# Router logits of a four-layer kernel: the router weights as the stationary operand, turned back by small transposes

## The diff under test

For each quarter the 24 logit matmuls (4 tiles x 2 halves of the contraction x 3 passes, tokens stationary, 8 columns moving) become 6 with the router weights stationary and 512 tokens moving, which give the logits as [8, 512] in `tr[0]`. ScalarE copies that to SBUF (`lgT`), and a new TensorE stage LGT turns it back by four transposes of [8, 128] into `tr[1]`, where VectorE reads it as before. The first step of the routing on VectorE and ScalarE moves from ROUTE0 to LGT, one expert step behind the logits. In the opening LGT stands behind HID of quarter 1 on TensorE, and on VectorE the whole routing of quarter 0 moves behind it. ROUTE0 of quarters 1, 2 and 3 (and TURN1 of 3) comes one step or one place earlier.

```diff
@@ -1081,6 +1081,7 @@
         shift = sb("shift2", [P, 2, NT])
         xr = sb("xr", [P, QT, C])
         lg1 = sb("lg1", [P, QT, E1])
+        lgT = sb("lgT", [E1, QN])
         red = sb("red", [P, QT])
         p1 = sb("p1", [P, QT, E1])
         top = sb("top", [P, QT, E1])
@@ -1121,6 +1122,7 @@
         dve_c, act_c = sem("dve_c2"), sem("act_c2")
         stored = sem("stored")
         topped = sem("topped")
+        lgT_ps, lgT_sb = sem("lgT_ps"), sem("lgT_sb")
         x2_low, w1_low = sem("x2_low"), sem("w1_low")
         mul_ok, hi_ok, lo_ok = sem("mul_ok"), sem("hi_ok"), sem("lo_ok")
         whi_ok, wlo_ok, hlo_ok, r1_ok = sem("whi_ok"), sem("wlo_ok"), sem("hlo_ok"), sem("r1_ok")
@@ -1138,37 +1140,38 @@
 
 
         (ADD, STAT0, SCALE0_OF, NORM, TURN, LIN0, LIN1, SIG0, SIG1, Y0_LAST, SCAN0, SCAN1, HID, STAT1, SCALE1_OF,
-         SCALE1, TURN1, ROUTE0, ROUTE1, ROUTE2, SHARE, XNORM0, XNORM1, DONE, STAT2, SCALE2_OF, NORM2) = range(27)
+         SCALE1, TURN1, ROUTE0, ROUTE1, ROUTE2, SHARE, XNORM0, XNORM1, DONE, STAT2, SCALE2_OF, NORM2, LGT) = range(28)
 
         opening = {
             "pe": ((Y0_LAST, 0), (Y0_LAST, 1), (TURN, 0), (Y0_LAST, 2), (LIN0, 0), (TURN, 1), (LIN1, 0),
                     (Y0_LAST, 3), (LIN0, 1), (HID, 0), (LIN1, 1), (TURN, 2), (LIN0, 2), (TURN1, 0), (LIN1, 2),
-                    (ROUTE0, 0), (HID, 1),),
+                    (ROUTE0, 0), (HID, 1), (LGT, 0),),
             "dve": ((ADD, 0), (STAT0, 0), (ADD, 1), (NORM, 0), (STAT0, 1), (TURN, 0), (ADD, 2), (NORM, 1),
                     (STAT0, 2), (TURN, 1), (SCAN0, 0), (NORM, 2), (SCAN1, 0), (ADD, 3), (HID, 0), (STAT1, 0),
-                    (TURN, 2), (SCALE1, 0), (SCAN0, 1), (TURN1, 0), (SCAN1, 1), (STAT0, 3), (ROUTE0, 0), (ROUTE1, 0),
-                    (ROUTE2, 0), (HID, 1),),
+                    (TURN, 2), (SCALE1, 0), (SCAN0, 1), (TURN1, 0), (SCAN1, 1), (STAT0, 3), (HID, 1), (LGT, 0), (ROUTE1, 0),
+                    (ROUTE2, 0),),
             "act": ((NORM, 0), (TURN, 0), (NORM, 1), (LIN0, 0), (TURN, 1), (LIN1, 0), (NORM, 2), (LIN0, 1),
-                    (TURN, 2), (LIN1, 1), (SCALE1, 0), (LIN0, 2), (TURN1, 0), (LIN1, 2), (ROUTE0, 0),),
+                    (TURN, 2), (LIN1, 1), (SCALE1, 0), (LIN0, 2), (TURN1, 0), (LIN1, 2), (ROUTE0, 0), (LGT, 0),),
             "pool": ((SCALE0_OF, 0), (SCALE0_OF, 1), (SIG0, 0), (SCALE0_OF, 2), (SIG1, 0), (SIG0, 1), (SCALE1_OF, 0),
                     (SIG1, 1), (SIG0, 2), (SIG1, 2), (SCALE0_OF, 3),),
         }
         beside = {0: ((SHARE, 0), (STAT1, 1)), 1: ((SCALE1_OF, 1), (XNORM0, 0), (NORM, 3)),
-                  2: ((SCALE1, 1), (SCAN1, 2), (TURN1, 1), (SCAN0, 2)), 3: ((XNORM1, 0),), 4: ((ROUTE0, 1),),
+                  2: ((SCALE1, 1), (SCAN1, 2), (TURN1, 1), (SCAN0, 2)), 3: ((XNORM1, 0), (ROUTE0, 1)), 4: ((LGT, 1),),
                   5: ((HID, 2), (ROUTE1, 1), (XNORM0, 1)), 6: ((ROUTE2, 1), (XNORM1, 1)),
                   7: ((SHARE, 1), (STAT1, 2)), 8: ((SCALE1_OF, 2), (TURN, 3)),
                   9: ((SCALE1, 2), (DONE, 0), (LIN0, 3), (SIG0, 3)), 10: ((XNORM0, 2), (TURN1, 2), (STAT2, 0)),
-                  11: ((LIN1, 3), (SIG1, 3), (SCALE2_OF, 0)), 12: ((ROUTE0, 2), (SCAN0, 3)),
+                  11: ((ROUTE0, 2), (LIN1, 3), (SIG1, 3), (SCALE2_OF, 0)), 12: ((LGT, 2), (SCAN0, 3)),
                   13: ((ROUTE1, 2), (NORM2, 0)), 14: ((ROUTE2, 2), (XNORM1, 2)), 15: ((SHARE, 2), (SCAN1, 3)),
                   16: ((HID, 3),), 17: ((STAT1, 3),), 18: ((DONE, 1), (SCALE1_OF, 3)), 19: ((STAT2, 1),),
-                  20: ((SCALE2_OF, 1), (SCALE1, 3)), 21: ((NORM2, 1), (XNORM0, 3)), 22: ((TURN1, 3),),
-                  23: ((ROUTE0, 3),), 24: ((ROUTE1, 3), (XNORM1, 3)), 25: ((ROUTE2, 3),), 26: ((SHARE, 3),),
+                  20: ((SCALE2_OF, 1), (SCALE1, 3)), 21: ((TURN1, 3), (NORM2, 1), (XNORM0, 3)), 22: ((ROUTE0, 3),),
+                  23: ((LGT, 3),), 24: ((ROUTE1, 3), (XNORM1, 3)), 25: ((ROUTE2, 3),), 26: ((SHARE, 3),),
                   27: ((DONE, 2),), 28: ((STAT2, 2),), 29: ((SCALE2_OF, 2),), 30: ((NORM2, 2),),
                   36: ((DONE, 3), (STAT2, 3), (SCALE2_OF, 3), (NORM2, 3))}
 
         in_order = list(opening["pe"]) + [u for i in sorted(beside) for u in beside[i]]
-        tr_uses = [[u for u in in_order if u[0] in (TURN, HID, TURN1, (ROUTE0, SHARE)[i])] for i in range(2)]
-        tr_read = {TURN: (x2_low, 2), HID: (h_add, 2), TURN1: (hlo_ok, 2), ROUTE0: (lg_sub, 1), SHARE: (wrow_sb, 1)}
+        tr_uses = [[u for u in in_order if u[0] in ((TURN, HID, TURN1, ROUTE0), (TURN, HID, TURN1, LGT, SHARE))[i]] for i in range(2)]
+        tr_read = {TURN: (x2_low, 2), HID: (h_add, 2), TURN1: (hlo_ok, 2), ROUTE0: (lgT_sb, 1), LGT: (lg_sub, 1),
+                   SHARE: (wrow_sb, 1)}
 
         block = ctx.enter_context(nc.Block())
 
@@ -1370,6 +1373,11 @@
                     act.activation(hT_hi[:, q, k, :].bitcast(F32R), tr[k][:, :], ACT.Copy,
                                    scale=m.rms[:, k:k + 1]).then_inc(hT_ok, 1)
 
+            def lgT_out(q):
+                act.wait_ge(lgT_ps, q + 1)
+                at_least(act, lg_ps, q)
+                act.copy(lgT[:, :], tr[0][0:E1, :]).then_inc(lgT_sb, 1)
+
             def lg_out(q):
                 act.wait_ge(lg_sub, q + 1)
                 act.activation(p1[:, :, :], lg1[:, :, :], ACT.Exp).then_inc(lg_exp, 1)
@@ -1386,6 +1394,8 @@
                 elif g == TURN1:
                     hT_out(q)
                 elif g == ROUTE0:
+                    lgT_out(q)
+                elif g == LGT:
                     lg_out(q)
                 elif g in (XNORM0, XNORM1):
                     act.wait_ge(xr_ok, QT * (q + 1))
@@ -1552,7 +1562,7 @@
 
                 dve.wait_ge(lg_ps, q + 1)
                 at_least(dve, w_ok, q)
-                z = tr[0][:, 0:QT * E1].rearrange("p (n e) -> p n e", e=E1)
+                z = tr[1][:, 0:QT * E1].rearrange("p (n e) -> p n e", e=E1)
                 v = tick(dve.tensor_reduce(red[:, :], z, AX.X, ALU.max))
                 dve.wait_ge(dve_c, v)
                 dve.tensor_tensor(lg1[:, :, :], z, red[:, :].unsqueeze(2).to_broadcast(wide), ALU.subtract
@@ -1621,7 +1631,7 @@
                     scaled(q, range(2))
                 elif g == TURN1:
                     h_low(q)
-                elif g == ROUTE0:
+                elif g == LGT:
                     route_in(q)
                 elif g == ROUTE1:
                     route_out(q)
@@ -1770,11 +1780,16 @@
                 pe.wait_ge(hlo_ok, 2 * (q + 1))
                 pe.wait_ge(r1_ok, 2)
                 tr_free(pe, ROUTE0, q, 0)
+                for k in range(2):
+                    w = three_passes(tr[0][0:E1, :], (r1_hi[:, k, :], r1_lo[:, k, :]),
+                                     (hT_hi[:, q, k, :], hT_lo[:, q, k, :]), k == 0, k == 1)
+                w.then_inc(lgT_ps, 1)
+
+            def turn_logits(q):
+                pe.wait_ge(lgT_sb, q + 1)
+                tr_free(pe, LGT, q, 1)
                 for t in range(QT):
-                    for k in range(2):
-                        at = slice(t * P, (t + 1) * P)
-                        w = three_passes(tr[0][:, t * E1:(t + 1) * E1], (hT_hi[:, q, k, at], hT_lo[:, q, k, at]),
-                                         (r1_hi[:, k, :], r1_lo[:, k, :]), k == 0, k == 1)
+                    w = pe.transpose(tr[1][:, t * E1:(t + 1) * E1], lgT[:, t * P:(t + 1) * P], ident[0:E1, 0:E1])
                 w.then_inc(lg_ps, 1)
 
             def last_y0(t):
@@ -1795,6 +1810,8 @@
                     h_T(q)
                 elif g == ROUTE0:
                     logits(q)
+                elif g == LGT:
+                    turn_logits(q)
                 elif g == SHARE:
                     pe.wait_ge(w_ok, q + 1)
                     tr_free(pe, SHARE, q, 1)
```

## The program it belongs to

```python
x = _layernorm(x + attention(x)); x = _layernorm(x + expert_choice_ffn(x))
x = _layernorm(x + gated_scan(x)); x = _layernorm(x + moe(x))

def moe(x):                       # E, F, K = 8, 128, 2;  t = 2048 tokens, d = 256
    ht = rmsnorm(x).reshape(-1, d)
    logits = ht @ router_w        # (2048, 256) @ (256, 8)
    probs = softmax(logits)
    topv, topi = top_k(probs, K)
    topv = topv / sum(topv)
    w_dense = zeros((t, E)).at[arange(t)[:, None], topi].set(topv)
    g, u = einsum('td,edf->tef', ht, w_gate), einsum('td,edf->tef', ht, w_up)
    eo = einsum('tef,efd->ted', silu(g) * u, w_down)
    sh = silu(ht @ sw_gate) * (ht @ sw_up) @ sw_down
    return einsum('te,ted->td', w_dense, eo) + sh
```

## Where the time went without the edit

| | |
|---|---|
| median of 3 runs | 424.22 us (423.0 to 425.73) |
| profiled execution | 425.44 us, span 423.7 us |
| mean granted TensorE clock | 0.975 |
| TensorE matmul | 367.5 us busy, 87% |
| TensorE weight load | 286.9 us, 68% |
| VectorE | 301.5 us, 71% |
| GpSimd | 200.2 us, 47% |
| ScalarE | 198.8 us, 47% |

### Profiler output for the unedited kernel

One profiled execution on the slowest core, in us unless ns is written; L12 is line 12 of the kernel. 1 busy time (PEld: TensorE's weight loads), 2 busy tenths in 40 slices (PEclk: granted clock), 3 DMA queues, 4 the chain that ended last, 5 costly groups with the idle time before them and its releaser, 6 DMA issues. The chain is left out here.

```text
span 423.7 us, 7993 instructions
## 1 busy us (share of the span) xinstructions
PE 367.5 (87%) x2723; PEld 286.9 (68%) x2740; DVE 301.5 (71%) x874; ACT 198.8 (47%) x437; POOL 200.2 (47%) x305
## 2 busy tenths in 40 slices
PE   5857899999998977663998979999999999999981
PEld 3435666766665655342687758888988889888871
DVE  4258799889877746888997784885487874567443
ACT  3103667666666763762446442545253363334331
POOL 9720242633343551973233254564555663446561
PEclk9999999999999999998899899999999998799997
DMA  4545654553533300000000031020222033022401
GB/s 120 166 119 153 185 158 140 147 157 106 165 110 103 104 2 0 3 0 0 3 0 2 27 99 51 25 77 26 48 91 63 34 67 101 0 76 55 119 2 50
DMA packets 30312, 31.29 MB, mean 74 GB/s; under 512 B 3616, under 2 KB 23456, under 8 KB 30272
## 3 DMA queue, kind: packets, MB, share of 16 engines
q1 hardware_dynamic: 28539, 29.80, 24.1%
q10 hardware_dynamic: 1733, 0.99, 1.0%
HBM read 21.99 MB, written 8.59 MB: 72 GB/s over the span
## 5 line engine op out<-in xcount | busy, mean ns | idle before, releaser
L625 DVE TENSOR_REDUCE mx<-abank 128x2 f32<-128x512 f32 (+1 forms) x96 | 63.8, 684 | 24.8 <-PE abank L784 24.6
L509 ACT ACTIVATE probs<-bbank 128x512 f32<-128x512 f32 x96 | 55.5, 599 | 29.8 <-PE bbank L800 28.9
L407 POOL TENSOR_SCALAR_AFFINE_SELECT probs<-probs 128x1024 f32<-128x1024 f32 x32 | 35.0, 1094 | 69.5 <-ACT probs L509 69.5
L1295 POOL TENSOR_TENSOR act_lo<-act_in,act_hi 128x256 fp32r<-128x256 f32 x72 | 53.1, 760 | 26.9 <-ACT act_hi L1406 26.3
L1731 PE MATMUL mm<-hT_hi,w_hi 128*128 128x512 f32 x144 | 59.4, 413 | 0.8 <-DVE uw L1654 0.6
L1731 PE MATMUL mm<-hT_hi,w_lo 128*128 128x512 f32 x144 | 58.1, 403 | 0.0
L1731 PE MATMUL mm<-hT_lo,w_hi 128*128 128x512 f32 x144 | 57.8, 402 | 0.0
L1301 POOL TENSOR_TENSOR act_in<-half,uw 128x256 f32<-128x256 f32 x32 | 31.0, 970 | 53.8 <-DVE uw L1654 53.8
L1638 DVE SCALAR_TENSOR_TENSOR half<-half,mm 128x512 f32<-128x512 f32 x36 | 24.7, 686 | 37.7 <-ACT half L1411 37.5
L1406 ACT CAST act_hi<-act_in 128x256 fp32r<-128x256 f32 x72 | 27.6, 406 | 42.3 <-DVE act_in L1657 34.4
L1731 PE MATMUL dn<-w_hi,act_hi 128*128 128x256 f32 x144 | 41.2, 286 | 3.4 <-POOL act_lo L1295 3.4
(11 more groups left out here) (249 smaller groups left out, 827.9 us busy)
## 6 DMA issues: line engine op xcount, KB each, us to landing
wb<-shares SPq DMA_DIRECT2D x32, 256.0 KB, 3.3
qT<-pieces SPq DMA_DIRECT2D x16, 224.0 KB
pieces<-piece SPq DMA_DIRECT2D x15, 192.0 KB, 5.1
kT<-pieces SPq DMA_DIRECT2D x14, 192.0 KB
x<-in_L_attn_x SPq DMA_DIRECT2D x8, 256.0 KB, 3.9
out<-x SPq DMA_DIRECT2D x8, 256.0 KB, 3.4
pieces<-piece SPq DMA_DIRECT2D x15, 128.0 KB, 4.0
w<-in_L_ffn_w_down SPq DMA_DIRECT2D x1, 1024.0 KB, 5.3
```

The source lines that it names most:

```text
L407: pool.affine_select(out=part, in_=part, compare_op=ALU.is_ge, fill=0.0, base=0, pattern=[[0, 8], [1, P]], channel_multiplier=-1).then_inc ...
L509: act.activation(probs[:, u, k % 6, :], bbank[n % 3][:, :], ACT.Exp, scale=SCALE).then_inc(b_exp, 1)
L625: dve.tensor_reduce(mx[:, t, par, pairs[0]:pairs[-1] + 1], abank[n % 2][:, :].rearrange("p (h s) -> p h s", h=len(pairs)), AX.X, ALU.max). ...
L1295: pool.tensor_tensor(act_lo[:, j % 2, at].bitcast(F32R), act_in[:, j % 2, at], act_hi[:, j % 2, at], ALU.subtract).then_inc(lo_ok, 1)
```

## On the chip

The kernel now needs 0.78% less time.

| | before | after |
|---|---|---|
| median | 425.05 us (421.78 to 428.34, 16 runs) | 421.59 us (419.24 to 424.1, 16 runs) |
| ratio | 1 | 0.9922, 95% interval 0.9896 to 0.9948 |
| profiled execution, span | 423.7 us | 421.1 us |
| mean granted TensorE clock of it | 0.975 | 0.976 |

The change gained 0.8%, some 3.3 us by the ratio. Two more measurements of the same kernel, made with the experiments on other chips, gave 0.9965 (0.9939 to 0.999) and 0.9948 (0.9925 to 0.9971), that is 1.5 and 2.2 us. The ratios compare fast executions alone, while the medians are over all of them, so the two can differ by a microsecond.

A forecast was written before the change was run, and what follows sets the result against it. The prediction took the kernel to be bound by TensorE where the change acts. From 424.2 us it took 2.6 for shorter logits and 2.2 for the clock, added 0.2, and forecast 419.6 us, range 417.0 to 422.5.

The forecast's parts named there:

- shorter logits: Logits of quarters 1 to 3: six wide matmuls and four transposes, 1.8 us, replace 24 small ones; together 2.6 us gained.
- the opening: Quarter 0's routing about 2 us later, first gate matmuls perhaps at full clock: between 0.5 us gained and 1 us lost.
- a gain of over 1%: Whole kernel: faster by over 1% given chance 0.53, within 1% 0.43, slower 0.04.
- 0.75 us for a quarter: Gain from replacing the 24 small logit matmuls, forecast for each of quarters 1 and 2.
- 1.1 us for quarter 3: Gain from replacing quarter 3's 24 small logit matmuls, which took 2.92 us before.
- The clock term: Behind quarter 3's logits: half-clock stretch goes with the small matmuls, three in four, on average some 2.2 us gained.
- adverse way: Quarter 0's weights land 3 us later, clock still falls once later, copies hold up casts: 426 us; slower given 0.04.

## Looking back

### Why the prediction was right in its time and wrong in two of its parts

The prediction was 419.6 us (417.0 to 422.5) from 2.6 us of shorter logits, 2.2 us of clock, and about nothing for the opening. The kernel took 421.59, against 425.05 for the kernel before. The way was right and the time inside the range, but a gain of over 1% had been given the greater chance, and it came to 0.8%.

**The main cause is the shorter logits.** With the 24 matmuls of 8 columns put back in quarters 1 to 3 at the places where the kernel before has them, and everything else left as changed, the kernel took 425.89 us where the changed one beside it took 423.25: 2.6 us. In the chain of waits 24 small matmuls took 2.57 us, 0.107 each, and delayed the next group by another 0.13; six of 512 columns took 1.40, the four transposes 0.34 and the delay behind them 0.22, so 2.70 became 1.96. The prediction's 0.75 us for a quarter was right for quarters 1 and 2, in part by luck: it left out both delays and put the transposes at 0.44, and these nearly cancel. The 1.1 us for quarter 3 was not right: 0.35 of it was the slower clock, already falling inside the group. In return the logits of quarter 1, one expert step earlier, filled 0.4 us in which TensorE had waited for VectorE.

The small matmuls follow each other every 0.107 us. The Trainium skill, "TensorE: Matmul & The Clock Gate", section "LDWEIGHTS (loading the stationary operand)", says that a weight load's time goes by its stationary columns at 1.2 per ns, which for 128 columns is an estimate of 0.107 us. The spacing in the trace agrees; the record of one such load is longer, 0.19 us. That the weight load is what sets the spacing is the reading of this agreement and was not tested by itself.

**The clock term was the step that failed.** The prediction read 5.33 us instead of 2.75 at a granted clock of 0.50 behind quarter 3's logits, and gave three in four that it was caused by the small matmuls and would go with them, for 2.2 us. One profile is one execution. With the small matmuls back the clock stayed at 1.00 behind all three groups of that trace, the kernel was slower by 2.6 us (3.0 by the ratios) where issue alone explains 2.7, and the low-clock time of an execution (twice the span times what the mean clock lacks to 1) was 25.0 us against 24.6. That leaves little for the clock, though not certainly nothing: the means of the executions are 3.1 us apart (95% interval 2.1 to 4.2), so up to 1.5 us is not excluded.

Only when the small matmuls were issued twice, 5.1 us in a row, did the clock fall to 0.50 at every group, and the time rose by 15.2 us where issue alone explains 7.7. So the mechanism exists, and what was seen behind quarter 3 may well belong to it. Of nine groups of 24 in all traces two had such a fall, the other one behind quarter 0 with the opening put back; both then lasted 6.8 us. But falls came without these matmuls as well: in attention and the first router's search at places that moved from one execution to the next, and in the opening of every kernel. The Trainium skill, same page, section "What's actually happening", says that a clock gate goes by how busy TensorE has been recently; here TensorE was recorded as fully busy with matmuls of 8 columns ahead of all three falls of the doubled groups.

**A stall was overlooked.** The change also moved quarter 3's transposes to expert step 21, where ScalarE normalises for 2.07 us. Its casts came late and TensorE idled 1.38 us before the down projection, and the first matmuls behind it were slower by 0.2. Moved back by one step, the kernel took 421.52 us against 423.25 beside it, 1.7 us less (1.3 by the two traces), and the idle time was gone from its trace. The prediction spoke of held-up casts as its adverse way, but blamed the new copy of the logits, which in fact costs 0.58 us of ScalarE and no time of the path in quarters 1 to 3. Had it read the diff's order of stages against ScalarE's list, this 1.6 us would have stood in the sum.

**The opening** was put at between 0.5 us gained and 1 lost. The traces show about 0.4 us lost: TensorE waits 0.76 us for the copy and 1.03 for the addition, and the clock falls there as before. The routing was foreseen to be 2 us later, and it is, by 2.0 us; but only 0.4 us of that reaches VectorE's wait for the broadcast row, since the transposition of the weights stands behind twelve gate matmuls in TensorE's list and had 2.6 us to spare. In two of the traces with the changed opening those twelve ran at full clock, and there TensorE waited 0.33 us for the weights. The kernel with the opening undone took 421.84 us against 421.88, so the loss could not be told from zero.

**What stays open.** The parts that can be counted at full clock give 2.2 + 0.4 - 1.6 - 0.4 = 0.6 us gained; measured were 3.3 us, and 1.5 and 2.2 us when it was measured again. So 2.7 us of the first measurement are not accounted for. The two first traces, taken by themselves, do add up: with the 3.1 us that the slow stretch behind quarter 3's logits cost in the trace of before, the parts make 3.7 us, against 3.8 between the same two places of the traces. What is not known is how often the kernel before has that stretch.

Low-clock time of an execution was 2.3 us less in the changed kernel than in before in the first of the two repetitions and 4.0 us less in the other (24.6 against 26.9, 21.8 against 25.8); of these only the second is clear of noise. Priced at half, as the small matmuls issued twice bear out where TensorE never stops (16.4 us more low-clock time, some 8 us beyond the issue), it would be 1 to 2 us and close the gap of the repetitions. But over the executions of one and the same kernel, 1 us more of low-clock time goes with only 0.2 us more time (slope over all kernels on record, each against its own mean), since part of it lies where TensorE waits anyway (in the trace of the changed kernel, the last 6 us, behind its last matmul at 411.6 us). At that price it is 0.5 to 0.8 us, and the counted parts come to 1.1 and 1.4 us against the 1.5 and 2.2 measured. Nor is it shown that the small matmuls are its source: with them put back the low-clock time was 25.0 us, as low as without them. That the time came out inside the range is thus partly luck: the missed stall took away what the clock was credited with.

### What to carry to other kernels

Matmuls of 8 moving columns with 128 stationary ones followed each other no faster than every 0.107 us here, so it paid to put the narrow operand on the stationary side and to turn the result back with small transposes: 24 became 6 plus 4, and 2.70 us became 1.96. Where TensorE was never idle this gain came through in full. But a stage moved to another step must be checked against the list of every engine that serves it, since 1.6 us lost behind one moved stage ate more than half of the gain. A stretch of low clock in a single profile is not a cost of the code that precedes it until a second execution, or a kernel that does more of the same, shows it again.

### What the runs showed that was not expected

- 48 matmuls of 8 columns back to back, with TensorE recorded as fully busy, were followed each time by a granted clock of 0.50, the lower of its two levels (1.2 GHz), which was reached inside the group or at its end; the group itself then took 7.68 us in quarter 1, where the fall came inside it, instead of 5.1.
- The eviction of the logits from PSUM took ScalarE 0.58 us for 8x512, as long as a plain 128x512 copy (0.58 to 0.60): turning the logits so that they lie on 8 partitions makes their copy no cheaper than a full tile's.
- A microsecond at the lower clock cost half a microsecond where TensorE never stopped, but only 0.2 us on the average of where it came by itself, so low-clock time cannot simply be halved and added up.
- The twelve gate and up matmuls behind the four tiny transposes take longer: 2.97 us instead of 2.75, a further 0.22 us that belongs to the price of turning back.
